# Mamba layers: the three columns carried between tiles written by ScalarE around the affine pass

**Profile.** One profiled execution on the slowest core, in us unless ns is written; L12 is line 12 of the kernel. 1 busy time (PEld: TensorE's weight loads), 2 busy tenths in 40 slices (PEclk: granted clock), 3 DMA queues, 4 the chain that ended last, 5 costly groups with the idle time before them and its releaser, 6 DMA issues. The chain is left out here.

```text
span 8178.8 us, 104479 instructions
## 1 busy us (share of the span) xinstructions
PE 6348.1 (78%) x18336; PEld 2211.0 (27%) x18336; DVE 6491.0 (79%) x7526; ACT 5248.9 (64%) x10782; POOL 5479.8 (67%) x4408
## 2 busy tenths in 40 slices
PE   6787778677878783788888877788888777787686
PEld 2222222122222221222222212222222113477242
DVE  6989999699999996399999993999999974422636
ACT  6777777577777773477777774667777763212646
POOL 5888888588888882388888892888888960000606
PEclk8888888788888886788888877888888888997888
DMA  4444444344444444487777872877777862235322
GB/s 92 98 97 106 99 99 109 68 99 103 106 94 107 101 101 123 117 182 175 177 178 180 182 184 65 186 177 177 181 180 181 186 142 85 112 111 163 92 55 72
DMA packets 579553, 1051.28 MB, mean 129 GB/s; under 512 B 101319, under 2 KB 136508, under 8 KB 574204
## 3 DMA queue, kind: packets, MB, share of 16 engines
q1 hardware_dynamic: 579260, 1048.34, 54.2%
HBM read 858.55 MB, written 189.54 MB: 128 GB/s over the span
## 5 line engine op out<-in xcount | busy, mean ns | idle before, releaser
L600 POOL TENSOR_TENSOR mamba_prod<-mamba_hs,mamba_BC_rep 128x512 f32<-128x512 f32 x1536 | 1932.6, 1271 | 387.2 <-DVE mamba_hs L552 365.9
L552 DVE TENSOR_TENSOR_SCAN mamba_hs<-mamba_dA,mamba_carry,mamba_dbx 128x512 f32<-128x512 f32 x1152 | 1464.3, 1271 | 0.0
L491 ACT ACTIVATE mamba_dA<-mamba_delta_rep,mamba_a_neg 128x512 f32<-128x512 f32 x1536 | 1090.4, 711 | 136.9 <-DVE mamba_hs L552 135.6
L1552 POOL TENSOR_TENSOR scan_b_prod<-scan_b_hs,scan_b_BC_rep 128x512 f32<-128x512 f32 x768 | 973.0, 1273 | 223.1 <-DVE scan_b_hs L1477 218.9
L1552 POOL TENSOR_TENSOR scan_a_prod<-scan_a_hs,scan_a_BC_rep 128x512 f32<-128x512 f32 x768 | 971.4, 1272 | 214.6 <-DVE scan_a_hs L1477 212.6
L539 DVE TENSOR_TENSOR mamba_dbx<-mamba_u_rep,mamba_BC_rep 128x512 f32<-128x512 f32 x1152 | 789.4, 685 | 318.7 <-PE mamba_u_rep L314 203.1
L282 PE MATMUL mamba_pre<-mamba_h,mamba_w_conv 96*96 96x512 f32 x1024 | 585.2, 712 | 323.9 <-POOL mamba_tails L568 272.1
L1863 POOL TENSOR_TENSOR ffn_sq<-ffn_xm 96x512 f32<-96x512 f32 x64 | 66.3, 1036 | 1113.5 <-DVE ffn_xm L1831 1102.4
L1120 PE MATMUL scan_a_u_rep<-scan_a_du,scan_a_sel 96*128 96x512 f32 x768 | 505.8, 746 | 246.0 <-DVE scan_a_hs L1477 245.5
L1120 PE MATMUL scan_b_u_rep<-scan_b_du,scan_b_sel 96*128 96x512 f32 x768 | 488.0, 722 | 257.6 <-DVE scan_b_hs L1477 257.1
L314 PE MATMUL mamba_u_rep<-mamba_du,mamba_sel 96*128 96x512 f32 x768 | 491.8, 728 | 160.0 <-DVE mamba_hs L552 152.9
(11 more groups left out here) (365 smaller groups left out, 13519.8 us busy)
## 6 DMA issues: line engine op xcount, KB each, us to landing
mamba_BC_rep<-bc_units SPq DMA_DIRECT2D x256, 512.0 KB, 10.5
scan_a_BC_rep<-proj_rows SPq DMA_DIRECT2D x512, 256.0 KB
scan_b_BC_rep<-proj_rows SPq DMA_DIRECT2D x512, 256.0 KB
mamba_delta_rep<-delta_units SPq DMA_DIRECT2D x512, 192.0 KB, 3.7
scan_a_delta_rep<-proj_rows SPq DMA_DIRECT2D x512, 192.0 KB, 3.5
scan_b_delta_rep<-proj_rows SPq DMA_DIRECT2D x512, 192.0 KB, 3.6
proj_rows<-scan_a_dbc SPq DMA_DIRECT2D x128, 224.0 KB, 2.3
proj_rows<-scan_b_dbc SPq DMA_DIRECT2D x128, 224.0 KB, 2.7
```

Of the source, the lines that this page charges most:

```text
L491: nc.scalar.activation(dA[:, s % RING_A], delta_rep[:, u, s // QUADS], ACT.Exp, scale=a_neg[:, s:s + 1]).then_inc(s_dA, 1)
L552: nc.vector.tensor_tensor_scan(hs[:, s % RING_H], dA[:, s % RING_A], dbx_bank(s)[:], carry[:, bass.ds(at, 1)], op0=ALU.mult, op1=ALU.add). ...
L600: pool.tensor_tensor(prod[:, (G * u + s) % RING_P], hs[:, s % RING_H], BC_rep[:, u, QUADS + s % QUADS], ALU.mult).then_inc(s_prod, 1)
L1552: pool.tensor_tensor(prod[:, (G * k + s) % RING_P], hs[:, (G * k + s) % RING_H], BC_rep[:, k, 2 + s % 2], ALU.mult).then_inc(s_prod, 1)
```

**Starting point.**

| | whole span, us | 700 to 1200 us |
|---|---|---|
| TensorE matmul | 6348.1 | 398.12 |
| VectorE | 6491.0 | 461.72 |
| ScalarE | 5248.9 | 361.05 |
| GpSimd | 5479.8 | 412.14 |
| granted clock of TensorE | 0.845 | 0.86 |

**Reference program.**

```python
h = (seq - mu) * jax.lax.rsqrt(var + EPS) * ln_g + ln_b
xz = h @ in_w
xs, z = jnp.split(xz, 2, axis=-1)
xp = jnp.pad(xs, ((0, 0), (DCONV - 1, 0), (0, 0)))
xc = sum((conv_w[:, k] * xp[:, k:k + L, :] for k in range(DCONV))) + conv_b   # DCONV = 4
xc = jax.nn.silu(xc)
dbl = xc @ xproj_w
delta = jax.nn.softplus(dt @ dt_w + dt_b)          # dt, Bm, Cm are columns of dbl
dA = jnp.exp(delta[..., None] * A)
dBx = delta[..., None] * Bm[:, :, None, :] * xc[..., None]
hstates = jax.lax.associative_scan(comb, (dA, dBx), axis=1)[1]
y = jnp.einsum('blds,bls->bld', hstates, Cm) + Dp * xc
y = y * jax.nn.silu(z)
return y @ out_w
```

**Patch.** ScalarE now copies the three carried columns into `h` ahead of the affine pass (new semaphore `s_before`), and after the pass computes the new last three columns of `h` once more, from the last three columns of `xh`, straight into `tails`. GpSimd's step 13 is gone. TensorE's first convolution matmul waits for `s_h` and `s_before`, and no longer for `s_tail`; GpSimd's next write of `xh` waits for `s_tail` in place of `s_h`.

```diff
@@ tensor, convolve
                     pe.wait_ge(s_h, m + 1)
-                    pe.wait_ge(s_tail, m + 1)
+                    pe.wait_ge(s_before, m + 1)
@@ scalar
             def affine(m):
+                wait(act, s_xz, 4 * m)
+                wait(act, s_tail, m - B + 1)
+                nc.scalar.activation(h[:, 0:K - 1], tails[:, bass.ds(m, 1)].rearrange("c a k -> c (a k)"), ACT.Copy
+                                     ).then_inc(s_before, 1)
                 act.wait_ge(s_xh, m + 1)
-                wait(act, s_xz, 4 * m)
-                wait(act, s_tail, m)
                 nc.scalar.activation(h[:, K - 1:K - 1 + T], xh[:], ACT.Identity, bias=ln_b[:], scale=ln_g[:]
                                      ).then_inc(s_h, 1)
+                nc.scalar.activation(tails[:, bass.ds(m + B, 1)].rearrange("c a k -> c (a k)"), xh[:, T - K + 1:T],
+                                     ACT.Identity, bias=ln_b[:], scale=ln_g[:]).then_inc(s_tail, 1)
@@ gpsimd
-            def tail(m):
-
-                wait(pool, s_xz, 4 * m)
-                pool.tensor_copy(h[:, 0:K - 1], tails[:, bass.ds(m, 1)].rearrange("c a k -> c (a k)"))
-                pool.wait_ge(s_h, m + 1)
-                pool.tensor_copy(tails[:, bass.ds(m + B, 1)].rearrange("c a k -> c (a k)"), h[:, T:T + K - 1]
-                                 ).then_inc(s_tail, 1)
-
             def normalise(m):
                 pool.wait_ge(s_rstd, m + 1)
                 pool.wait_ge(s_xm, m + 1)
-                wait(pool, s_h, m)
+                wait(pool, s_tail, m)
                 pool.tensor_tensor(xh[:], xm[:], rstd[:], ALU.mult).then_inc(s_xh, 1)
@@ gpsimd, ahead_step
                 if s == 6:
                     normalise(m)
-                elif s == 13:
-                    tail(m)
```

More of the change, by code:

```diff
@@ L141, in mamba_phase @@
         s_ln, s_rstd, s_xh, s_h, s_tail = p.sem("ln"), p.sem("rstd"), p.sem("xh"), p.sem("h"), p.sem("tail")
+        s_before = p.sem("before")
         s_xz, s_raw, s_silu = p.sem("xz"), p.sem("raw"), p.sem("silu")
```

**Effect.** Run time stayed within half a per cent, down by 0.39%.

The changed kernel takes 8146.16 us against 8175.73 us, 12 runs of each: ratio 0.9961, 95% interval 0.9947 to 0.9975. A second set of 10 runs gave 0.9971 (0.9959 to 0.9982). So it is faster by 0.3 to 0.4%: 30 us between the medians of the first set, 18 us between those of the second (8169.82 and 8151.49 us). The prediction had said 54 us.

What follows compares the result with a forecast made beforehand. VectorE was taken to set the pace in the Mamba layers, busy 461.72 of 500 us. From 8166 us, 64 us of stalls come off over 64 tiles and 10 us are given back: 8112 us, range 8020 to 8180 us.

Steps and rivals of the forecast that it cites:

- The main cause: TensorE's convolution: with the tail copies on ScalarE instead of GpSimd, its matmul starts 5 us earlier; 54 us expected overall.
- The first sort of stall: VectorE standing still after TensorE's late convolution and spreading of u: 1.77 us, in some tiles only, would come off.
- The second sort: VectorE's stall on the next spreading, 1.48 us in about every second tile, would go as TensorE's convolution backlog goes.
- The third sort: TensorE waits for a scan, the projection behind the silu comes 4.33 us late: stays, and gives back 10 us.
- The strongest way to the other side: Every tile has the 4.33 us late projection: 277 against 203.1 us, ending 75 us above, near 8240; slower by over 0.5%: 0.10.

**Why the prediction was right in direction and too large.**

**The main cause.** The change is faster because TensorE's convolution no longer waits for GpSimd's turn. The prediction told this cause right, and expected 54 us from it; about 30 came. The changed kernel runs at 0.9961 of the time before. With TensorE held again at GpSimd's step and the two small copies ahead of the release, while ScalarE still did the real work, it ran at 1.0014. With the same two copies on GpSimd but no hold it ran at 0.9961. The copies' 0.2 us each mattered inside the hold: with the hold but without them the kernel ran at 0.9984. On ScalarE the two passes take 0.19 and 0.37 us; the prediction had put them at 0.2 us each.

**The first sort of stall** (VectorE short of u ahead of scan 19 of a tile's 24, where it makes the product of step 20, because TensorE was held at the convolution) was left with 17 of the 64 us that the prediction added up. It measured 20.2 and 18.9 us before and zero after. Right.

**The second sort** (1.48 us ahead of the first scan of every second tile) was put down to a backlog that TensorE carries out of the convolution, and 47 us of the gain were booked on it. This is the step that failed. The stalls were 44.8 us before and 46.0 us after, 24 times in each. They are VectorE's turn of the loop, whose body was two tiles long. With four tiles in the body they stood only at every fourth tile, 10 times in all, and the kernel ran at 0.9938. With fewer than half as many turns they still summed to 38.3 us, though, some 8 us less, while that kernel was some 20 us faster than the changed one; the source of the rest is not known.

The kernel before shows it already. Two lines of VectorE's timeline:

```profile
1008.80 0.70 DVE L539 TENSOR_TENSOR mamba_dbx<-mamba_u_rep,mamba_BC_rep 128x512 f32<-128x512 f32 x1 [1.77 <-issue]
...
1101.97 0.70 DVE L539 TENSOR_TENSOR mamba_dbx<-mamba_u_rep,mamba_BC_rep 128x512 f32<-128x512 f32 x1 [1.48 <-PE mamba_u_rep L314]
```

And the changed kernel, only the lines that show an idle time:

```profile
717.13 0.70 DVE L544 TENSOR_TENSOR mamba_dbx<-mamba_u_rep,mamba_BC_rep 128x512 f32<-128x512 f32 x1 [2.55 <-issue]
740.00 0.70 DVE L544 TENSOR_TENSOR mamba_dbx<-mamba_u_rep,mamba_BC_rep 128x512 f32<-128x512 f32 x1 [2.65 <-PE mamba_u_rep L315]
784.71 0.70 DVE L544 TENSOR_TENSOR mamba_dbx<-mamba_u_rep,mamba_BC_rep 128x512 f32<-128x512 f32 x1 [0.85 <-PE mamba_u_rep L315]
809.78 0.70 DVE L544 TENSOR_TENSOR mamba_dbx<-mamba_u_rep,mamba_BC_rep 128x512 f32<-128x512 f32 x1 [1.31 <-PE mamba_u_rep L315]
```

The two lines of the first view are 93.17 us apart, the first and the last of the second view 92.65 us. That is two tiles, and all four are the same instruction: the product for step 1 of an even tile. In each kernel it is once given to "issue" and once to TensorE. But this instruction waits for the same count of the semaphore of u as the one before it, step 0 of the same block, which had already run. So TensorE cannot have held it; the label names a semaphore that the instruction waits for, not what cost the time. The 203.1 us in 81 places that the prediction read as waits for u hold 14 of these turns, and also one wait of 57.64 us at the start of a layer, which is no stall between steps.

**The third sort** (the projection behind the silu comes late, and with it the spreading of u that stands behind it in TensorE's order, ahead of scan 11) was expected to grow by 10 us, since TensorE would wait longer for a scan and then run slowly. It shrank, from 102.0 and 108.7 us to 75.5 and 89.9 us. TensorE does wait longer, but the projection did not start later: 8.1 to 8.2 us after the end of scan 3 in all four traces, on average. It ran faster. The projection's matmuls, before and after, from the pages (busy us, mean ns of one, then the idle before them):

```profile
L299 PE MATMUL mamba_pre<-mamba_xz,mamba_w_proj 96*96 96x512 f32 (+1 forms) x512 | 348.2, 844 | 157.9 <-ACT mamba_xz L421 157.9
```

```profile
L300 PE MATMUL mamba_pre<-mamba_xz,mamba_w_proj 96*96 96x512 f32 (+1 forms) x512 | 317.9, 779 | 147.0 <-ACT mamba_xz L426 147.0
```

The eight matmuls of a tile take from 3.67 to 7.06 us by the clock granted to TensorE. Timeline of TensorE, and the granted clock (PEclk) of the two stretches, in the kernel before:

```profile
1025.40 3.67 PE L299 MATMUL mamba_pre<-mamba_xz,mamba_w_proj 96*96 96x512 f32 x8 [1.25 <-ACT mamba_xz L421]
...
1118.57 7.06 PE L299 MATMUL mamba_pre<-mamba_xz,mamba_w_proj 96*96 96x512 f32 x8 [1.75 <-ACT mamba_xz L421]
```

```profile
1025.40:1028.80 3.40, 3.40 (x8) 1.52 (x9) 3.40 (x4) 3.39 (x7) 2.70 (x3) 1.00 0.01 2
1118.57:1125.46 6.89, 6.89 (x8) 2.65 (x9) 3.62 (x4) 6.85 (x14) 3.14 (x4) 0.50 0.10 30
```

At 1.00 (2.4 GHz) the stretch takes half the time that it takes at 0.50 (1.2 GHz), and the stall of 4.33 us from which the prediction took this sort came behind the second of the two. In the two traces before the change 11 and 10 of the 64 projections ran at the higher clock throughout, in the two after it 25 and 21. The Trainium skill, page "TensorE: Matmul & The Clock Gate", Part 1, says that an idle TensorE is throttled to half its pulses and that activity releases it. This trace agrees as to the half, 3.67 against 7.06 us. What TensorE did before differs little in these two cases: it had stood idle for 2.50 us some 9 us earlier in the first, for 2.86 us in the second. What made the projection run fast more often is not settled. It is not the hold: with TensorE held again and ScalarE doing the copies, the stalls ahead of scan 11 stayed at 81.9 and 82.3 us, without and with two spare copies on GpSimd, and the projection's matmuls were busy for 324.7 and 331.0 us, as in the two traces of the changed kernel (317.9 and 330.7 us) and not as in those of the kernel before (348.2 and 352.5 us). So the 20 us or so at this place (69.8 to 89.9 us in six traces of kernels where ScalarE writes the columns, 102.0 and 108.7 us in two of the kernel before) came with ScalarE's way of writing them, or are partly scatter, and where TensorE was held the stalls ahead of scan 19 were in return up to 37.9 us.

**A term that the prediction lacked.** VectorE reaches the end of a tile earlier and meets the DMAs that spread B and C, ahead of scan 23: nothing before, 8.4 and 10.6 us after, and nothing again in the two kernels where TensorE was held. About half of what scan 19 gave was taken back here.

**The sum**, from the means of two traces each: scan 19 -19.6, scan 11 -22.7, scan 23 +10.6, scan 0 +3.0, together -28.7 us, against 29.6 us between the medians of the first set and 18.3 us between those of the second; that it meets the first so well is in part luck. What is shown is that TensorE's old hold, given back together with the copies ahead of its release, takes the whole gain away; that the stalls ahead of scan 11, the larger part of this sum, fell because of the hold is not. The prediction came out too fast by the 47 us booked on a stall that belongs to the loop. The fall at the projection, where it had expected a loss, made up for a part of that, which was luck and not its mechanism.

**The strongest way to the other side**, all tiles in the slow case with 4.33 us each, did not come: a stall of over 4.2 us at that place stands three and seven times in the two traces before, once and never in those after, and the sum there fell. Such a case would also have cost more than the 75 us that the prediction gave it, as 57.64 of the 203.1 us that it set against it belong to the start of a layer.

**What to carry to other kernels.**

Where one engine works in a fixed order, waiting for a small operation of a busy engine costs that engine's whole backlog and not the operation's own 0.2 us; where it can be done, put such an operation on the engine that writes the data next to it. Count only what reaches the engine that sets the pace, though; here 272 us of TensorE's waiting had 20 us of VectorE's stalls behind them. Before a stall is given to a cause, lay the stalls out by their step in the tile: one that recurs with the loop's period at the same instruction is likely the loop's, whatever releaser the profile names, and a longer body of the loop tests it.

**What was not expected of the hardware.**

A turn of the loop cost VectorE 1.9 us on average with a body of two tiles (24 turns, 44.8 us). With four tiles in the body it cost 1.2 to 2.5 us in the first layer and 3.8 to 7.1 us in the second, whose source is the same. The packets of the two instruction queues in the first 3150 us rose from 175 with the body of two tiles to 270 with that of four. The Trainium skill, "Advanced Engine Details and Errata", Control Flow Timing, has a branch at 51 to 108 ns; the mean turn of 1.9 us measured here is over ten times that, so by that figure the branch itself is not what costs. The same page, ISA Cache, gives the sequencers an instruction cache of only two lines of 256 instructions; whether the turns are reloads of it no run here shows.

With TensorE held again at GpSimd's step and two spare copies ahead of the release, but the real work on ScalarE, the kernel was slower than before by 0.14% (0.03 to 0.26%). What that small cost consists of was not looked into.
